# Rotary embedding token-major, a context laid out channel-first, and new instruction orders in a four-layer kernel

**Profiler page.** How to read it: one execution, slowest core, us unless ns; L and a number is a source line. 1 busy time by engine, 2 the same in 40 slices (tenths; PEclk the granted TensorE clock), 3 DMA queues, 4 the chain that set the end, 5 groups by cost and what they waited for, 6 DMA issues and landing times.

```text
span 1707.3 us, 53088 instructions
## 1 busy us (share of the span) xinstructions
PE 1580.4 (93%) x18690; PEld 1469.6 (86%) x18690; DVE 1366.3 (80%) x2703; ACT 969.6 (57%) x1819; POOL 965.0 (57%) x1652
## 2 busy tenths in 40 slices
PE   0579999999999999999999999999999999999986
PEld 0468999999999999999999999999999999999975
DVE  5377888888888888888888888888888888888852
ACT  3145665655556565565665555566655556656542
POOL 4345655565566556555655655565565556556542
PEclk9789999999999999999999999999999999999997
DMA  6000000000000000000000000000000000000000
GB/s 213 13 14 8 21 19 19 12 13 19 12 19 19 19 13 12 19 14 17 19 19 18 6 19 19 12 19 19 19 6 19 19 12 19 19 19 6 7 7 14
DMA packets 33743, 34.26 MB, mean 20 GB/s; under 512 B 2289, under 2 KB 33201, under 8 KB 33585
## 3 DMA queue, kind: packets, MB, share of 16 engines
q1 hardware_dynamic: 33712, 33.86, 6.4%
HBM read 25.47 MB, written 8.39 MB: 20 GB/s over the span
## 4 chain that ended last, share of the span: by engine, by line
PE 75%; POOL 12%; ACT 5%; issue 4%; DVE 2%; DMA 1%; SPq 0%; ACTq 0%; POOLq 0%; DVEq 0%
PE bank L405 22%; PE bank L412 10%; PE bank L438 6%; PE bank L421 6%; PE bank L842 6%; PE bank L587 4%; PE bank L781 4%; POOL ab_k_lo L1754 3%; PE bank L428 3%; PE bank L850 3%; PE bank L452 3%; POOL ab_y L1768 2%; POOL cd_t L1695 2%; PE bank L473 2%; ACT ab_qv_hi L1028 2%
## 5 line engine op out<-in xcount | busy, mean ns | idle before, releaser
L1749 POOL TENSOR_TENSOR h_lo<-cd_t,h_hi 128x256 fp32r<-128x256 f32 x192 | 144.3, 765 | 268.3 <-ACT h_hi L1154 265.0
L1139 ACT ACTIVATE cd_p<-bank,kcols 128x512 f32<-128x512 f32 x256 | 188.2, 777 | 46.9 <-PE bank L763 46.9
L1368 DVE TENSOR_TENSOR ab_p<-bank,decay 128x512 f32<-128x512 f32 x256 | 161.5, 683 | 37.9 <-PE bank L587 35.9
L1439 DVE TENSOR_REDUCE mx<-bank 128x4 f32<-128x512 f32 x256 | 159.1, 684 | 35.9 <-PE bank L721 35.9
L1147 ACT ACTIVATE cd_t<-bank 128x256 f32<-128x256 f32 x192 | 73.1, 382 | 87.7 <-PE bank L412 84.1
L1707 POOL TENSOR_TENSOR cd_xb<-x,bias 128x512 f32<-128x512 f32 x32 | 41.8, 1307 | 130.4 <-DMA out_x<-cd_xb 130.4
L842 PE MATMUL bank<-d_down_hi,h_hi 128*128 128x256 f32 x384 | 114.0, 319 | 0.6 <-ACT h_hi L1154 0.6
L405 PE MATMUL bank<-cd_x_hi,d_gate_hi 128*128 128x256 f32 x384 | 107.0, 299 | 2.3 <-ACT cd_x_hi L1016 1.6
L1715 POOL TENSOR_TENSOR ab_p<-cd_p 128x512 f32<-128x512 f32 x64 | 83.0, 1297 | 34.2 <-DVE cd_p L1339 34.2
L405 PE MATMUL bank<-cd_x_hi,d_gate_lo 128*128 128x256 f32 x384 | 101.2, 285 | 0.0
L405 PE MATMUL bank<-cd_x_hi,d_up_lo 128*128 128x256 f32 x384 | 101.2, 285 | 0.0
(11 more groups left out here) (300 smaller groups left out, 5926.2 us busy)
## 6 DMA issues: line engine op xcount, KB each, us to landing
cin<-in_ctx SPq DMA_DIRECT2D x32, 256.0 KB, 2.7
xin<-in_x SPq DMA_DIRECT2D x32, 256.0 KB, 2.7
out_x<-cd_xb SPq DMA_DIRECT2D x32, 256.0 KB, 2.2
decay<-in_decay SPq DMA_DIRECT2D x1, 1024.0 KB, 7.8
bias<-in_bias SPq DMA_DIRECT2D x1, 512.0 KB, 4.6
ab_p<-in_sel SPq DMA_DIRECT2D x1, 512.0 KB, 5.7
cd_p<-in_d_gate SPq DMA_DIRECT2D x2, 256.0 KB, 2.9
cd_t<-in_d_up SPq DMA_DIRECT2D x2, 256.0 KB, 5.0
```

Of the source, the lines that this page charges most:

```text
L1139: act.activation(flat(CD.p[:, g]), bank[:], ACT.Exp, bias=kcols[:, s, 1:2], scale=kcols[:, s, 0:1]).then_inc(r.drained(f"c_score{4 * s + g ...
L1368: dve.tensor_tensor(AB.p[:, g].rearrange("k c a q -> k c (a q)"), bank[:].rearrange("k (c n) -> k c n", c=NC), decay[:].rearrange("k (c h) ...
L1439: dve.tensor_reduce(mx[:].rearrange("q (c g) s a -> q g s c a", g=4)[:, g, s], bank[:].rearrange("q (c a k) -> q c a k", c=NC, a=2), AX_X, ...
L1749: pool.tensor_tensor(h_lo[:, i % 2, :], CD.t1[:, half_], raw(h_hi[:, i % 2, :]), ALU.subtract).then_inc(S["d_h_lo"].sem, 1)
```

**Old kernel.**

- time, median of 3 runs: 1707.54 us (1707.48 to 1708.52)
- the profiled execution: its time / its span: 1709.15 / 1707.3 us
- busy share of the span: TensorE, VectorE, ScalarE, GpSimd: 93%, 80%, 57%, 57%
- TensorE matmuls in all: 18690
- DMA, mean share of 16 engines: 20 GB/s, 6.4%

**Computes.**

```python
def _xpos(x, downscale):
    ...
    x1, x2 = (x[..., ::2], x[..., 1::2])
    rot = jnp.stack((-x2, x1), axis=-1).reshape(x.shape)
    return x * cos_s + rot * sin_s
# layer A: 16 heads of 16 channels
q = jnp.einsum('bld,hde->bhle', query, W_Q)
k = jnp.einsum('bld,hde->bhle', key, W_K)
v = jnp.einsum('bld,hde->bhle', value, W_V)
q = _xpos(q, downscale=False)
k = _xpos(k, downscale=True)
sim = jnp.einsum('bhnd,bhsd->bhns', q, k) * _decay_mask(L, H)[None]
ret = jnp.einsum('bhns,bhsd->bhnd', sim, v)
...
# all layers
x = x + _L0_xattn_ref(_layernorm(x), ctx_1024, ctx_1024, ...)
x = x + _L0_ffn_ref(_layernorm(x), ...)
x = x + _L1_xattn_ref(_layernorm(x), ctx_1024, ctx_1024, mask, ...)
x = x + _L1_ffn_ref(_layernorm(x), ...)
```

**Patch.** The swapped weights and their projections are gone. Queries and keys are projected token-major (tokens on the partitions), so that a head's pairs of channels are neighbours in the free dimension. VectorE makes the product with the cosines in one pass and the product with the sines in two strided half passes; GpSimd adds, TensorE transposes the sums to channel-major into two new PSUM uses (q_T, k_T), ScalarE takes the high half from there and VectorE the low half. The host hands over the context with channels first; it is loaded so, ScalarE rounds it to the high half and GpSimd subtracts for the low half, with no transpose. The low half of layer C's keys moves from VectorE to GpSimd, that of layer A's keys from GpSimd to VectorE. A normalised activation signals once in place of twice. The order of the calls on all engines and the order of the PSUM uses are new: the pass now begins with the key transpose and the values of layer A of group k, and stages of group k-1 that were in pass k-1 have moved to the next pass.

```diff
-        names = ["a_q", "a_q_rot", "a_k", "a_k_rot", "a_v", "a_gate", "a_out",
+        names = ["a_q", "a_k", "a_v", "a_gate", "a_out",
                  "b_r", "b_k", "b_v", "c_q", "c_k", "c_v", "c_out"]
-        cin = sb("cin", [P, GS, D])
+        cin = sb("cin", [P, GS, NC, P])
...
             def load_ctx(u):
                 if later(u):
-                    sp.wait_ge(*r.full(u - 1, "ctx_T"))
+                    sp.wait_ge(*S["a_c_hi"].after(u - 1))
+                    sp.wait_ge(*S["a_c_lo"].after(u - 1))
...
# TensorE
-            def ctx_T(u):
-                ...
-                transposes(bank, cin[:].rearrange("p s c -> p (s c)")).then_inc(r.filled("ctx_T"), 1)
...
-                channel_major(bank, (("a_q", 0), ("a_q", P)), AB.x_hi)
+                token_major(bank, "a_q", AB.x_hi)
...
-            def a_q_rot(u):      # and a_q_rot_lo, a_k_rot, a_k_rot_lo
-                channel_major(bank, (("a_q_rot", 0), ("a_q_rot", P)), AB.x_hi)
...
+            def a_q_T(u):        # and a_k_T with rotated[1]
+                pe.wait_ge(*S["a_qk"].after(u, 1))
+                transposes(bank, rotated[0]).then_inc(r.filled("q_T"), 1)
...
# ScalarE
             def ctx_hi(u):
-                act.activation(flat(c_hi), bank[:], ACT.Copy).then_inc(S["a_c_hi"].sem, 1)
+                act.activation(c_hi[:].rearrange("p c (s t) -> p c s t", s=GS), cin[:].rearrange("p s c t -> p c s t"), ACT.Copy).then_inc(S["a_c_hi"].sem, 1)
...
# VectorE
             def a_rotate(u, i):
-                item = ("q", "q_rot", "k", "k_rot")[i]
+                item = ("q", "k")[i]
                 bank = r.bank(item)
                 dve.wait_ge(*r.full(u, item))
-                dve.tensor_tensor(rows(products[i]), rows(bank[:]), table(i), ALU.mult).then_inc(r.drained(item), 1)
+                dve.tensor_tensor(by_head(products[2 * i]), by_head(bank[:]), table(2 * i), ALU.mult)
+                for turn in range(2):
+                    ins = dve.tensor_tensor(by_head(products[2 * i + 1])[:, :, turn:HD:2], by_head(bank[:])[:, :, 1 - turn:HD:2],
+                                            turned(2 * i + 1, turn), ALU.mult)
+                ins.then_inc(r.drained(item), 1)
...
             def a_qv_low(u):
-                                             rows(rotated[0]), cols[:, COL["even"] + par:COL["even"] + par + 1],
+                                                   rows(bank[:]), cols[:, COL["even"] + par:COL["even"] + par + 1],
...
+            def a_k_low(u):
+                dve.tensor_tensor(flat(AB.k_lo), bank[:], raw(flat(AB.k_hi)), ALU.subtract).then_inc(r.drained("k_T"), 1)
...
# GpSimd
+            def ctx_lo(u):
+                pool.tensor_tensor(c_lo[:].rearrange("p c (s t) -> p c s t", s=GS), cin[:].rearrange("p s c t -> p c s t"),
+                                  raw(c_hi[:].rearrange("p c (s t) -> p c s t", s=GS)), ALU.subtract).then_inc(S["a_c_lo"].sem, 1)
...
# GpSimd, body
+                if i is not None:
+                    c_xb(i)
+                if j is not None:
+                    b_k2_lo(j)
+                if i is not None:
+                    norm(D_norm, i, "d", CD.xb, CD.t1[:])
+                if j is not None:
+                    c_kcols(j)
+                    k_low(CD, CD.qk[:, 1, :], j, "c")
...
                 if n is not None:
-                    k_low(AB, rotated[1], n, "a")
...
# TensorE, body (begin and end of the new order)
+                if u is not None:
+                    a_k_T(u)
+                if j is not None:
+                    b_recept_lo(j)
+                if u is not None:
+                    a_v(u)
...
+                if n is not None:
+                    a_q_T(n)
+                if u is not None:
+                    b_recept(u)
                 if j is not None:
                     c_out(j)
                     c_out_lo(j)
```

More of the change, by code:

```diff
@@ L54 @@
 BANK_ITEMS = {
[12 rows of a table removed]
+    "bank0": [["a_score3", 0], ["a_score7", 0], ["rough0", 1], ["hidden2", 2], ["c_score2", 1], ["x_T", -1], ["x1_T", 0],
+        ["c_o_T1", 1], ["c_y_T", 1]],
+    "bank1": [["a_score1", 0], ["hidden0", 2], ["rough2", 1], ["c_score1", 1], ["c_score5", 1], ["k", -1], ["c_out", 1]],
+    "bank2": [["x3_T", 2], ["hidden1", 2], ["a_o_T", 0], ["rough5", 1], ["max_T", 1], ["a_y_T", 0], ["c_score4", 1],
+        ["q", -1], ["recept", 0]],
+    "bank3": [["k_T", 0], ["a_score2", 0], ["a_score6", 0], ["c_q", 1], ["rough7", 1], ["hidden4", 2], ["c_o0", 1],
+        ["c_v", 0]],
[4 rows of a table added]
 }
@@ L358, in body @@
                 n = group(k + 1)
+                u = group(k)
                 i = group(k - 2)
+                if u is not None:
+                    mask(u)
                 if n is not None:
@@ L498, in a_v_lo @@
             def a_v_lo(u):
-                pe.wait_ge(*r.read(u, "ctx_T"))
+                pe.wait_ge(*S["a_c_lo"].after(u))
                 token_major_lo(r.bank("v"), "a_v", c_lo).then_inc(r.filled("v"), 1)
@@ L517, in a_q @@
                 pe.wait_ge(*S["a_x_hi"].after(u))
[L518 removed]
+                token_major(bank, "a_q", AB.x_hi)
             def a_q_lo(u):
                 pe.wait_ge(*r.read(u, "x_T"))
[L522 to L533 removed]
+                token_major_lo(r.bank("q"), "a_q", AB.x_lo).then_inc(r.filled("q"), 1)
             def a_k(u):
@@ L539, in a_k, with a_k_T @@
                 pe.wait_ge(*S["a_c_hi"].after(u))
-                channel_major(bank, (("a_k", 0), ("a_k", P)), c_hi)
+                token_major(bank, "a_k", c_hi)
             def a_k_lo(u):
[L543 to L555, removed]
+                pe.wait_ge(*S["a_c_lo"].after(u))
+                token_major_lo(r.bank("k"), "a_k", c_lo).then_inc(r.filled("k"), 1)
+            def a_q_T(u):
+                bank = r.bank("q_T")
+                if r.reused(u, "q_T"):
+                    pe.wait_ge(*r.free(u, "q_T"))
+                pe.wait_ge(*S["a_qk"].after(u, 1))
+                transposes(bank, rotated[0]).then_inc(r.filled("q_T"), 1)
+            def a_k_T(u):
+                bank = r.bank("k_T")
+                if r.reused(u, "k_T"):
+                    pe.wait_ge(*r.free(u, "k_T"))
+                pe.wait_ge(*S["a_qk"].after(u, 2))
+                transposes(bank, rotated[1]).then_inc(r.filled("k_T"), 1)
             def a_scores(u, s):
@@ L567, in a_scores @@
                 if s == 0:
-                    pe.wait_ge(*S["a_qv_lo"].after(u))
-                    pe.wait_ge(*S["a_k_lo"].after(u))
+                    pe.wait_ge(*r.read(u, "q_T"))
+                    pe.wait_ge(*r.read(u, "k_T"))
                 done = scores_lo(AB, banks, s, True)
@@ L859, in body @@
                 i = group(k - 2)
-                if i is not None:
+                if u is not None:
[5 more added lines that the diff above has]
+                if j is not None:
+                    b_mix(j)
+                    b_mix_lo(j)
+                if u is not None:
+                    a_gate(u)
+                    a_v_lo(u)
+                    a_scores(u, 0)
+                if i is not None:
+                    x3_T(i)
+                if u is not None:
+                    a_gate_lo(u)
+                    a_scores(u, 1)
+                if i is not None:
+                    d_hidden(i, 0)
+                if u is not None:
+                    a_attend(u, 0)
+                if j is not None:
+                    c_x_T(j)
+                if i is not None:
+                    d_hidden_lo(i, 0)
+                    d_hidden(i, 1)
+                    d_hidden_lo(i, 1)
+                if j is not None:
+                    c_q(j)
+                    c_q_lo(j)
+                if u is not None:
+                    a_attend(u, 1)
+                if j is not None:
+                    c_rough(j, 0)
+                if u is not None:
+                    a_o_T(u)
+                    c_k(u)
+                    c_k_lo(u)
+                if j is not None:
+                    c_rough(j, 1)
+                if i is not None:
+                    d_hidden(i, 2)
+                    d_hidden_lo(i, 2)
+                    d_down(i, 0)
                     d_hidden(i, 4)
-                    d_hidden(i, 5)
-                    d_down(i, 0)
-                    d_hidden_lo(i, 4)
                     d_down_lo(i, 0)
+                    d_hidden(i, 3)
+                    d_hidden_lo(i, 3)
                 if j is not None:
@@ L875, in body @@
                 if i is not None:
+                    d_hidden_lo(i, 4)
+                    d_down_lo(i, 1)
                     d_down(i, 2)
+                if u is not None:
+                    a_y_T(u)
+                if i is not None:
+                    d_hidden(i, 5)
                     d_down_lo(i, 2)
                 if u is not None:
-                    a_y_T(u)
+                    a_out(u)
+                    a_out_lo(u)
+                if i is not None:
+                    d_hidden_lo(i, 5)
```

(272 more changed lines are left out.)

174 lines of the change are left out of this document (16 added, 158 removed), and 16 rows, old and new, of the table BANK_ITEMS.

**Outcome.** Change in run time: -2.6%.

| | before | after |
|---|---|---|
| time, median of 4 runs each | 1707.51 us | 1662.32 us (1661.12 to 1662.83) |
| ratio, 95% interval | | 0.9736 (0.9719 to 0.9752) |
| span of the profiled execution | 1707.3 us | 1658.9 us |
| TensorE matmuls | 18690 | 18050 |
| time of one group of two sequences, by the same VectorE pass from group to group | 49.60 us | 48.30 us |

What follows compares the result with a forecast made beforehand. The prediction took TensorE to be at its limit, so its net saving of 2.25 us per group over 32 groups would lie on the path. The sum was 1707.5 - 72 - 2 = 1633 us, range 1603 to 1668.

Steps and rivals of the forecast that it cites:

- TensorE's work sets the period, and 2.88 us of it leave: TensorE, per group: 24 projection matmuls at 0.12 us leave, four more transposes cost 0.63; net -2.25 us, -72 us in all.
- VectorE stays below the limit: VectorE, per group: ends near 42 us of a 47.35 us period, slack falling from 7.6 to about 5 us.
- The strided half passes: VectorE rotation: four strided half-width passes replace two of 0.684 us, a change of 0 to +1.4 us per group.
- The low halves of the masked queries: VectorE, masked lows: they keep at most their 1.27 us.
- TensorE's wait of 1.0 us per group stays: TensorE, per group before: works 48.6 of 49.60 us and waits 1.0; the forecast adds no new wait.
- GpSimd gains a pass and that does not matter, as it is not the limit: GpSimd, per group: about one pass of 1.30 us net on 29.5, without becoming the limit.
- The longer path of the rotation was the named danger: Projection to scores, two hand-overs longer: 3.5 us more TensorE waiting per group would give 1747 us; slower by over 0.2%: 0.09.
- Two weights fewer, 2 us: Kernel start: two weights fewer save a few microseconds, taken as 2.

**Why the prediction was right in direction and too large by 29 us.**

The main cause of the outcome: TensorE is the limit and has about 2.25 us less to do per group (24 matmuls of 0.12 us out, four 128-column transposes more in), but it now waits 1.05 us per group for VectorE ahead of the transposes of layer C's output. The new GpSimd pass for the low half of the context causes that wait, as it lengthens two VectorE passes ahead of them from 0.48 to 1.52 us; with that pass cut to 8 of 128 tokens the wait was gone. The kernel went from 49.60 to 48.30 us per group and from 1707.51 to 1662.32 us, where 1633 was forecast.

- **TensorE's work sets the period, and 2.88 us of it leave.** Right. With 24 matmuls of the same size put back the kernel took 1720.69 us against 1709.11 before, so the rest of the change alone makes it no faster. Between that kernel and the one with the small GpSimd pass, neither of which has the new wait, the period differs by 50.10 - 47.23 = 2.87 us. TensorE's busy time went from 48.6 to 46.7 us per group, 46.35 was forecast.
- **VectorE stays below the limit.** Right as a sum: 84.4% busy, 40.8 us per group where about 42 were forecast. The strided half passes took 0.41 us each, 1.66 for the two projections together where the range was 1.4 to 2.7. The low halves of the masked queries, forecast at 1.27 at most, took 0.75. They now read a PSUM bank; before, the first of a group's two took 0.74 us from SBUF too, and only the second, which met a running GpSimd pass, took 1.78, so 1.27 was the mean of a free and a held pass.
- **TensorE's wait of 1.0 us per group stays.** This is the step that failed. By its busy time TensorE was idle 1.0 us per group before and 1.6 after. The distances between the starts of all its matmuls show more, as no length hides a wait there: what they hold above 0.13 us each rose from 4.67 to 5.60 us per group, +0.93, and the rest fell by 2.23, where 2.25 was forecast. The one new wait is 1.05 and the others together shrank a little. Times 32 the 0.93 is 30 us, which is the shortfall of 29 but for 1 us.
- **GpSimd gains a pass and that does not matter, as it is not the limit.** Its load (30.5 us per group, 63%) was judged rightly and its effect wrongly; this is why the step above failed. The new pass of 1.5 us falls on VectorE's token shift, four passes with two inputs in SBUF, and the two that meet GpSimd passes take 1.52 us instead of 0.48. VectorE is without a gap from there to the pass that TensorE waits for. With the new GpSimd pass computing 8 of 128 tokens only, all four took 0.48, the wait was gone, the period was 47.23 us (47.35 was forecast for the change) and the kernel took 1631.53 us (1633 was forecast; the kernel before took 1709.11 on the same chip). With the pass put on VectorE instead, where it adds 0.69 us and a wait of 0.95, all four were short too and the kernel took 1653.38 us.
- **The longer path of the rotation was the named danger.** It was not what held TensorE: with the two projections put back, or the GpSimd pass cut, the path is as long and TensorE does not wait for it. It lies close behind, though: with layer C's pass moved 0.6 us ahead on VectorE the time fell by only 8.8 us to 1655.19, as the transposes of the rotated queries then waited.
- **Two weights fewer, 2 us.** About 4 us of the gain lie outside the 32 periods. How they split between start and drain was not tried.

The Trainium skill has the rule for the collision: in "SBUF — State Buffer", section "SBUF: two separate sides", it says that VectorE and GpSimd share a pair of SBUF ports, and that a VectorE operation with two SBUF inputs and a GpSimd operation that reads SBUF exclude each other: "whichever ... starts first gets the pair for the whole instruction; the other fully blocks". The traces agree: a token-shift pass took 0.48 us alone and 1.52 beside a GpSimd pass of 1.48 to 1.52, the second of the held passes ended 0.29 us behind the GpSimd pass that it met, and passes with one input in PSUM were not lengthened.

The kernel before had the collision too, at other places. Two of its groups of rows on VectorE (400 to 1400 us) have the same line and shape and differ in their means:

```profile
L1406 DVE SCALAR_TENSOR_TENSOR ab_qk<-ab_t,cols,xs 128x256 f32<-128x256 f32 x40 | 39.6, 1031 | 0.7
L1406 DVE SCALAR_TENSOR_TENSOR ab_t<-ab_t,cols,xs 128x256 f32<-128x256 f32 x40 | 17.4, 472 | 0.0
```

Its timeline of VectorE shows the token shift and the low halves of the masked queries, and its timeline of GpSimd the passes beside them:

```profile
1035.34 0.69 DVE L1402 TENSOR_TENSOR ab_t<-xs 128x512 f32<-128x512 f32 x1 [0.72 <-ACT xs L1079]
1036.07 1.98 DVE L1406 SCALAR_TENSOR_TENSOR ab_qk<-ab_t,cols,xs 128x256 f32<-128x256 f32 x2
1037.96 0.87 DVE L1406 SCALAR_TENSOR_TENSOR ab_t<-ab_t,cols,xs 128x256 f32<-128x256 f32 x2
1038.76 0.24 DVE L1459 RECIPROCAL rz<-bank 128x16 f32<-128x16 f32 x1
...
1044.98 2.44 DVE L1344 SCALAR_TENSOR_TENSOR ab_qv_lo<-ab_p,cols,ab_qv_hi 128x512 fp32r<-128x512 f32 x2
```

```profile
1036.46 1.30 POOL L1707 TENSOR_TENSOR cd_xb<-x,bias 128x512 f32<-128x512 f32 x1 [4.11 <-DMA out_x<-cd_xb]
...
1045.50 1.38 POOL L1768 TENSOR_TENSOR ab_y<-ab_t,ab_y 128x512 fp32r<-128x512 f32 x1 [0.47 <-ACT ab_y L1103]
1046.84 1.75 POOL L1754 TENSOR_TENSOR ab_k_lo<-ab_p,ab_k_hi 128x512 fp32r<-128x512 f32 x1
```

One collision of the token shift became two, and the stretch from the start of its first pass to the start of the pass behind it grew from 3.42 to 4.40 us. That such passes collide was readable before: the mean of 1031 ns beside 472 is a free pass and a held one.

**What to carry to other kernels.**

Price a removed matmul by the distance between starts, not by its shown length, and then ask which wait its removal uncovers: here the first microsecond of 2.88 bought nothing. When work moves to GpSimd, look at which VectorE passes it will run beside: those with one input in PSUM kept their length here, those with two in SBUF did not, and a low total load of GpSimd (63%) says nothing on it. In a kernel bound by TensorE with in-order queues, VectorE passes that grow ahead of a hand-over to TensorE cost what exceeds TensorE's own work up to there: the 2.08 us by which two passes grew cost 1.05 us, and with 24 matmuls more on TensorE they cost nothing.

**What the runs showed of the hardware that was not expected.**

A VectorE pass of 128x256 fp32 with two SBUF inputs took 0.48 us alone and 1.52 us beside GpSimd, and cutting one GpSimd pass short freed two VectorE passes, since the second GpSimd pass then no longer met them. A strided pass over every second element of 128x512 in PSUM took 0.41 us, as much as a dense one of 256 elements (0.42). The low half of the masked queries took 0.74 us from SBUF when it started ahead of the GpSimd pass, 1.78 us from SBUF when that pass was running, and 0.75 us from a PSUM bank though a GpSimd pass ran beside it.
